# A scan layer whose output projection moves into the banks of the state sums, with its side work placed anew

### What is the reference?

```python
xs, z = split(einsum("blc,ec->ble", u, W_in), 2)          # D = 192 each
xc = silu(causal_conv(xs, conv_w, taps=3) + conv_b)
dt, Bm, Cm = split(einsum("bld,ed->ble", xc, W_x), [6, 16, 16])
delta = softplus(einsum("blr,dr->bld", dt, W_dt) + b_dt)
dA  = exp(delta[..., None] * A)                            # A = -exp(A_log), 16 states
dBu = delta[..., None] * Bm[:, :, None, :] * xc[..., None]
def step(h, inp):
    h = dA_t * h + dBu_t
    return h, einsum("bdn,bn->bd", h, C_t)
y = scan(step) + xc * D
out = einsum("bld,cd->blc", y * silu(z), W_out)            # added to the layer's input
```

### What does the change do?

The output projection of the chunk before writes to PSUM banks 0 and 1, which hold the state sums, once these are read; both halves run at step 4, and the skip product that opens the sums of a chunk moves to step 5. The gated product gets the last of the eight state slots as its place, and `xc` gets a second buffer. On ScalarE `copy_b` stands first in every step, ahead of the side work that stood in front of it at eight steps; the pieces of side work move to other steps, the SiLU is split in two, and so is the normalization. VectorE takes the statistics at step 6 and both additions of the result at step 4, and on TensorE and GpSimd the pieces move to match.

```diff
-        xc = sb("xc", [128, JB, T])
+        xc = sb("xc", [128, 2, JB, T])
...
+        gated = state[:, STATES - 1, :, :]
...
-        gated = sb("gated", [128, JB, T])
...
-                    if i in (9, 10, 11) and not last:
-                        spread_out(n + 1, i - 9)
-                    if i == 13 and not first:
+                    if i in (10, 11, 12) and not last:
+                        spread_out(n + 1, i - 10)
+                    if i == 7 and not first:
                         store(n - 1)
...
             def to_gated(n):
                 dve.wait_ge(gate_ready, n + 1)
                 dve.wait_ge(part_summed, (n + 1) * (N // 2))
-                v.tensor_tensor(gated[:], ps[:, 0:JB, :], slot(gate, n, 2).rearrange("p s j t -> p (s j) t"),
-                                ALU.mult).then_inc(gated_ready, 1)
+                v.tensor_tensor(gated, ps[:, 0:JB, :], slot_of(gate, n), ALU.mult).then_inc(gated_ready, 1)
 
             def to_result(n, half):
                 dve.wait_ge(projected, n * 2 + half + 1)
                 out = slot(tok, n, SLOTS)[:, :, :, 2 * half:2 * half + 2, :].rearrange("p s b i c -> p (s b) i c")
-                v.tensor_tensor(out, out, ps[:, BANK_7, 0:4 * C].rearrange("p (i b c) -> p b i c", i=2, b=2),
+                v.tensor_tensor(out, out, ps[:, half, 0:4 * C].rearrange("p (i b c) -> p b i c", i=2, b=2),
                                 ALU.add).then_inc(result_ready, 1)
...
                     if i == 3 and not first:
                         to_gated(n - 1)
+                    if i == 6 and not (isinstance(n, int) and n + 2 >= COUNT):
+                        statistics(n + 2)
                     scan(n, i, not last)
-                    if i == 8 and not (isinstance(n, int) and n + 2 >= COUNT):
-                        statistics(n + 2)
-                    if i == 8 and not first:
+                    if i == 4 and not first:
                         to_result(n - 1, 0)
-                    if i == 13 and not first:
                         to_result(n - 1, 1)
...
-            def normalize(m):
-                act.wait_ge(rstds_ready, m + 1)
-                wait_past(act, transposed, m * 2)
-                settle(act)
+            def normalize(m, b):
+                if b == 0:
+                    act.wait_ge(rstds_ready, m + 1)
+                    wait_past(act, transposed, m * 2)
+                    settle(act)
                 tokens = slot(tok, m, SLOTS).rearrange("p s b i c -> p (s b i) c")
-                for i in range(2 * PER):
+                for i in range(b * PER, (b + 1) * PER):
                     ins = s_.activation(normed[:].rearrange("p b i c -> p (b i) c")[:, i, :], tokens[:, i, :],
                                         ACT.Identity, bias=shift[:, i:i + 1], scale=rstds[:, i:i + 1])
-                ins.then_inc(normed_ready, 1)
+                    if i % PER == PER - 1:
+                        ins.then_inc(normed_ready, 1)
...
-            def silus(m):
+            def silu_of_xc(m):
                 act.wait_ge(raw_read, (m + 1) * 2 * JB)
-                wait_past(act, skipped, m)
-                s_.activation(xc[:], raw[:, 0, :, :], ACT.Silu).then_inc(xc_ready, 1)
-                s_.activation(slot(gate, m, 2).rearrange("p s j t -> p (s j) t"), raw[:, 1, :, :], ACT.Silu
-                              ).then_inc(gate_ready, 1)
+                wait_past(act, skipped, m - 1)
+                settle(act)
+                s_.activation(slot_of(xc, m), raw[:, 0, :, :], ACT.Silu).then_inc(xc_ready, 1)
+
+            def silu_of_gate(m):
+                s_.activation(slot_of(gate, m), raw[:, 1, :, :], ACT.Silu).then_inc(gate_ready, 1)
                 nc.scalar.preload_act_table_set("natural_log_exp_and_others")
...
+            to_raw(1, 0)
 
             def body(n, first, last):
                 more = not (isinstance(n, int) and n + 2 >= COUNT)
                 for i in range(N):
-                    if not last:
-                        if i == 0:
-                            to_raw(n + 1, 0)
-                        if i == 2:
-                            to_raw(n + 1, 3)
-                        if i == 4:
-                            to_raw(n + 1, 5)
-                        if i == 6:
-                            to_dbc(n + 1)
-                        if i == 7:
-                            to_v(n + 1, 1)
-                        if i == 8:
-                            to_e(n + 1, BLOCKS_1_2, 2)
-                        if i == 9:
-                            to_back(n + 1, BLOCK_0, 1)
-                    if i == 15 and more:
-                        to_u(n + 2, 1)
                     if i < N - 2:
                         copy_b(n, i + 2)
                     elif not last:
                         copy_b(n + 1, i + 2 - N)
+                    if not last:
+                        if i == 2:
+                            to_raw(n + 1, 3)
+                        if i == 3:
+                            to_raw(n + 1, 4)
+                        if i == 6:
+                            to_v(n + 1, 0)
+                        if i == 7:
+                            to_e(n + 1, BLOCK_0, 1)
+                        if i == 8:
+                            to_log(n + 1, BLOCK_0, 1)
+                        if i == 9:
+                            to_log(n + 1, BLOCKS_1_2, 2)
+                    if i == 5 and not last:
+                        silu_of_gate(n + 1)
                     if i in (10, 11, 12) and not last:
                         to_delta(n + 1, i - 10)
                     if i < N - 1:
                         if i == 1:
                             to_raw(n + 1, 2)
                         if i == 3:
-                            to_raw(n + 1, 4)
+                            to_raw(n + 1, 5)
                         if i == 4:
-                            silus(n + 1)
+                            silu_of_xc(n + 1)
+                        if i == 5:
+                            to_dbc(n + 1)
                         if i == 6:
-                            to_v(n + 1, 0)
+                            to_v(n + 1, 1)
                         if i == 7:
                             to_v(n + 1, 2)
-                            to_e(n + 1, BLOCK_0, 1)
                         if i == 8:
-                            to_log(n + 1, BLOCK_0, 1)
+                            to_e(n + 1, BLOCKS_1_2, 2)
                         if i == 9:
-                            to_log(n + 1, BLOCKS_1_2, 2)
-                        if i == 10:
+                            to_back(n + 1, BLOCK_0, 1)
                             to_back(n + 1, BLOCKS_1_2, 2)
-                    if i == 10 and more:
-                        guess_root(n + 2)
-                    if i == 12 and more:
-                        normalize(n + 2)
-                    if i == 14 and more:
-                        to_u(n + 2, 0)
+                    if more:
+                        if i == 9:
+                            guess_root(n + 2)
+                        if i == 11:
+                            normalize(n + 2, 0)
+                        if i == 12:
+                            normalize(n + 2, 1)
+                        if i == 13:
+                            to_u(n + 2, 0)
+                        if i == 14:
+                            to_u(n + 2, 1)
+                        if i == 15:
+                            to_raw(n + 2, 0)
 
...
+                pe.wait_ge(normed_ready, m * 2 + b + 1)
                 if b == 0:
-                    pe.wait_ge(normed_ready, m + 1)
-                    if not (isinstance(m, int) and m <= 2):
-                        pe.wait_ge(result_ready, m * 2 - 2)
                     wait_past(pe, delta_ready, m * JB)
                     wait_past(pe, dx_ready, m * JB)
...
             def skip(n):
                 wait_past(pe, gated_ready, n)
+                pe.wait_ge(result_ready, n * 2 + SEED)
+                settle(pe)
                 for j in range(JB):
-                    ins = t.matmul(ps[:, j, :], d_diag[:, j, :], xc[:, j, :], start=True, stop=False)
+                    ins = t.matmul(ps[:, j, :], d_diag[:, j, :], slot_of(xc, n)[:, j, :], start=True, stop=False)
                 ins.then_inc(skipped, 1)
...
                 pe.wait_ge(gated_ready, n + 1)
                 for i in range(2):
                     for j in range(JB):
-                        ins = t.matmul(ps[:, BANK_7, i * 2 * C:(i + 1) * 2 * C],
+                        ins = t.matmul(ps[:, half, i * 2 * C:(i + 1) * 2 * C],
                                        gated[:, j, :].rearrange("d (p i) -> d i p", i=PER)[:, 2 * half + i, :],
...
             def body(n, first, last):
                 more = not (isinstance(n, int) and n + 2 >= COUNT)
                 for i in range(N):
-                    if not last:
-                        if i == 0:
-                            project_in(n + 1, 1)
```

(82 more changed lines are left out.)

### Where does the old version spend its time?

The page is one execution under the profiler, slowest core; times in us unless marked ns, Lnnn a source line. Parts: engine busy times, 40 slices in busy tenths (PEclk is TensorE's granted clock), DMA queues, the critical chain, the costliest instruction groups (busy, mean ns, idle before and its releaser), DMA issues. The chain is left out here.

```text
span 10241.2 us, 158256 instructions
## 1 busy us (share of the span) xinstructions
PE 7837.9 (77%) x38534; PEld 3972.6 (39%) x38534; DVE 7679.8 (75%) x10627; ACT 5995.3 (59%) x9862; POOL 6242.1 (61%) x5957
## 2 busy tenths in 40 slices
PE   7999999997656777777777777777777777777665
PEld 5777777775432222222222222222222222222243
DVE  5555555555976888888888888888888888888798
ACT  3444444444656666666666666666666666666465
POOL 0111111113866777777777777777777777777788
PEclk9999999998768888888888888888888888888777
DMA  2112012201223343434343434343434343434322
GB/s 45 25 38 38 13 37 38 38 13 54 92 80 111 116 128 116 128 116 128 116 128 116 128 116 128 116 128 116 128 116 128 116 128 117 128 117 127 96 93 89
DMA packets 759906, 979.87 MB, mean 96 GB/s; under 512 B 295737, under 2 KB 394810, under 8 KB 759450
## 3 DMA queue, kind: packets, MB, share of 16 engines
q1 hardware_dynamic: 759450, 975.39, 33.2%
HBM read 664.61 MB, written 109.05 MB: 76 GB/s over the span
## 5 line engine op out<-in xcount | busy, mean ns | idle before, releaser
L1281 DVE TENSOR_TENSOR_SCAN mamba_state<-mamba_ps,mamba_carry,mamba_inflow 128x512 f32<-128x512 f32 x3072 | 3733.1, 1265 | 180.2 <-ACT mamba_ps L1418 179.2
L1560 POOL TENSOR_TENSOR mamba_state<-mamba_state,mamba_c_all 128x1536 f32<-128x1536 f32 x1024 | 3524.3, 3442 | 188.3 <-POOL mamba_carry L1555 188.3
L1418 ACT ACTIVATE mamba_ps<-mamba_spread,mamba_a_neg 128x512 f32 (+1 forms) x3072 | 1972.3, 682 | 896.8 <-DVE mamba_state L1281 886.7
L1265 DVE TENSOR_TENSOR mamba_inflow<-mamba_spread,mamba_ps 128x1024 f32<-128x1024 f32 x1024 | 1249.5, 1220 | 621.9 <-ACT mamba_ps L1407 538.6
L1649 PE MATMUL mamba_ps<-mamba_state,mamba_fold 128*64 128x512 f32 x6144 | 1676.1, 688 | 38.7 <-POOL mamba_state L1560 38.7
L482 POOL COPY conv_staged<-conv_wide 64x240 f32 x640 | 285.6, 446 | 2109.1 <-PE conv_ps L506 1711.0
L1539 POOL TENSOR_TENSOR mamba_inflow<-mamba_spread,mamba_b_all 128x512 f32<-128x512 f32 x1024 | 1303.5, 1273 | 2.3 <-DMA mamba_spread<-mamba_raw 2.3
L408 ACT ACTIVATE conv_slope<-conv_ps,conv_coef 128x500 f32<-128x500 f32 x960 | 730.7, 768 | 573.3 <-PE conv_ps L515 526.9
L283 DVE TENSOR_TENSOR conv_poly<-conv_ps,conv_slope 128x500 f32<-128x500 f32 x960 | 647.4, 678 | 536.4 <-ACT conv_slope L408 534.3
L1605 PE MATMUL mamba_ps<-mamba_u_t,mamba_w_taps 96*64 96x512 f32 x2304 | 887.3, 737 | 115.2 <-ACT mamba_raw L1363 112.8
L1555 POOL TENSOR_TENSOR mamba_carry<-mamba_state,mamba_ones 128x3 f32<-128x3 f32 x1024 | 200.9, 196 | 1255.1 <-DVE mamba_state L1281 1253.9
(11 more groups left out here) (127 smaller groups left out, 10723.5 us busy)
## 6 DMA issues: line engine op xcount, KB each, us to landing
mamba_b_all<-bc_rows SPq DMA_DIRECT2D x2048, 128.0 KB, 2.8
mamba_c_all<-bc_rows SPq DMA_DIRECT2D x2048, 128.0 KB, 2.8
mamba_spread<-mamba_raw SPq DMA_DIRECT2D x768, 256.0 KB, 4.1
mlp_tok<-x SPq DMA_DIRECT2D x256, 192.0 KB, 2.4
conv_raw<-in_x SPq DMA_DIRECT2D x16, 1536.0 KB, 16.0
conv_image<-in_x SPq DMA_DIRECT2D x32, 768.0 KB, 9.1
x<-conv_image SPq DMA_DIRECT2D x32, 768.0 KB, 7.7
x<-mlp_tok SPq DMA_DIRECT2D x128, 192.0 KB, 1.9
```

The costliest lines, as they stand in the source:

```text
L1265: v.tensor_tensor(inflow[:, i % 2, 0:DVE_J, :], spread_of(n, i % 2, 1)[:, 0:DVE_J, :], ps[:, B_BANK, :].unsqueeze(1).to_broadcast([128, DV ...
L1281: v.tensor_tensor_scan(state[:, i % STATES, j, :], ps[:, DECAY_BANK + j, :], inflow[:, i % 2, j, :], start, ALU.mult, ALU.add).then_inc(st ...
L1418: ins = s_.activation(ps[:, DECAY_BANK + j, :], spread_of(n, i % 2, 0)[:, j, :], ACT.Exp, scale=a_neg[:, j, i // 2:i // 2 + 1])
L1560: g_.tensor_tensor(state[:, i % STATES, :, :], state[:, i % STATES, :, :], c_all[:, i % C_SLOTS, :].unsqueeze(1).to_broadcast([128, JB, T] ...
```

### How long did it take before?

| what | us |
|---|---|
| time of the program, median of 3 | 10242.53 |
| time of the profiled execution | 10243.36 |
| its span in the profile | 10241.2 |
| one chunk of the scan layer (from one `u_tail` copy on ScalarE at 7010.83 to the next at 7113.23) | 102.4 |
| busy in the whole span: TensorE / VectorE / ScalarE / GpSimd | 7837.9 / 7679.8 / 5995.3 / 6242.1 |
| all 3072 scans on VectorE, busy / idle just before them | 3733.1 / 180.2 |
| all 1024 inflow products on VectorE, busy / idle just before them | 1249.5 / 621.9 |
| all 1024 products with C on GpSimd, busy | 3524.3 |

### What happened to the run time?

New time over old: 0.9601, so faster.

The changed kernel takes 9835.7 us (4 runs, 9822.26 to 9845.37) against 10244.54 us: a ratio of 0.9601, with a 95% interval of 0.9586 to 0.9615, 409 us less. All of it lies in the scan layer: from the start of the first scan to that of the last, 6516.5 us before (3135.8 to 9652.3) and 6104.1 us after (3149.5 to 9253.6). A chunk takes 95.4 us where it took 101.8 (6104.1 and 6516.5, each with the last scan's 1.3 us added, over 64).

A forecast was written before the change was run, and what follows sets the result against it. No engine is full: VectorE stops for a late ScalarE, and GpSimd sets the floor. Of 19.0 us idle per chunk 8.3 stay; 10.7 less over 64 chunks make 685 us, so 9560 us, 8 in 10 between 9380 and 9850.

The forecast's parts named there:

- What bounds the layer: Scan layer: no engine is full; VectorE and GpSimd pass each step between them, and VectorE stops whenever ScalarE comes late.
- GpSimd's floor: Scan layer: GpSimd's undisturbed steps follow at 5.07 us, 81.1 us per chunk; VectorE's bursts against it add about 1 us.
- The idle time before the inflow falls from 9.9 to about 2.5 us per chunk: VectorE before the inflow products: copy first, projection a step sooner and split SiLU cut 9.9 us per chunk to about 2.5.
- The idle time before the scans stays at about 3: VectorE before the scans: 2.9 us per chunk stays about 3 or a little more, side work standing between copy and decay.
- The fear that the copy's wait would come back there: Before the scans: side work waiting for TensorE returns the copy's wait, plus 1.5 us per chunk; about 10340 us; slower 0.08.
- The idle time before the delta products falls from 4.4 to 2 us per chunk: VectorE before the delta products: 4.4 us per chunk falls to 2, delta sums no longer behind a late softplus half.
- The idle time before the result additions vanishes: VectorE before the result additions: the 1.8 us of idle time per chunk vanishes.
- The predicted remainder: VectorE's idle time in the scan layer: about 8.3 of 19.0 us per chunk stay, 10.7 go.

### Why was the prediction right in its direction and too large in its gain?

The main cause of the measured gain is that ScalarE's copy of B, and the decays behind it, no longer stand behind work that waits for TensorE, and in the order in which the parts were added it has two of about equal size. In the old kernel with the copy moved to the front of every step and nothing else, the time fell from 10243.65 to 10038.4 us. Splitting the SiLU on top of that left 10033.6 us. Taking away the SiLU's wait for the skip product as well, by having that product one step earlier, gave 9824.8 us, the changed kernel's 9835.7 us within its runs. So the place of the copy brought 205 us, and a SiLU of xc that does not wait for TensorE 209 us more; in the change the second buffer of xc does the latter. That the buffer does it there is read from the trace (the wait before the first table load, 2.59 us in the old kernel with the copy first, is gone) and from the build-up; the changed kernel with a single buffer was not tried, nor was the early skip product without the split SiLU, so the 209 us may need both.

The sizes depend on that order: put back behind the side work in the changed kernel, the copy costs only 138 us (9973.6 us). Nor does the copy act before the inflow products alone. Of the idle time that it took away in the old kernel, 174 us lay there (621.9 to 447.5) and 109 us before the delta products (341.4 to 232.1), where VectorE waits for sums of softplus pieces that TensorE makes; 67 us came back before the scans.

Everything else in the change (projection and additions at step 4 in the banks of the sums, the input projection a step earlier, the halved normalization, the statistics) amounts to nothing in sum, since without it the time is the same. That is a sum of gains and losses, not a proof that each piece is idle. Against the old kernel with the copy first, the split SiLU and the early skip product, the changed one waits 198 us more before the delta products (428.5 and 230.8 us) and 150 us less before the scans (170.1 and 320.1). The loss has a cause that a run shows: with one late piece of the softplus put ahead, the changed kernel took 9673.2 us, 152 us less than that old one. So the rest of the change is worth about 150 us, once this piece no longer hides it.

Point by point:

- *What bounds the layer*: VectorE stopping for a late ScalarE, not a full engine. This held; the 409 us are the fall of VectorE's idle time, 19.0 to 12.4 us per chunk, and GpSimd's floor of 5.07 us a step was not reached (95.4 us per chunk, 16 steps of 5.07 us are 81.1). That floor is not the highest one: VectorE's own work takes 83.1 us of a chunk in both kernels.
- *The idle time before the inflow falls from 9.9 to about 2.5 us per chunk*: measured 2.3. This was the right mechanism and size. The prediction named the copy's order, the early projection and the split SiLU for it. Of these the order counts; the split behind a moved copy does not by itself (5 us); and the projection need not be early, as the old kernel with the copy first, the split and the early skip product has 152.0 us before the inflow, the changed one 156.7. What counts as much as the order, the freed SiLU of xc, was not named, so that the size came out is in part luck.
- *The idle time before the scans stays at about 3*: measured 2.2. The fear that the copy's wait would come back there did not come true in the change; it did in part in the old kernel, where the scans' idle time rose from 180 us in the whole program to 247 with the copy first alone, and to 423 with the SiLU split but not freed.
- *The idle time before the delta products falls from 4.4 to 2 us per chunk*: measured 6.0. This is the step that failed. The prediction took it that the delta sums, in which TensorE adds the pieces of the softplus, no longer stood behind a late half of it; the last piece of block 0 had in fact gone from ahead of the decays of step 9 to behind them, and the stop moved from the second delta product to the first, 5.14 us long. With that one piece put ahead again the changed kernel took 9673.2 us, 162 us less, and its delta products waited 2.0 us per chunk, which is the forecast; about half of what went there came back before the scans (101 of 186 us in a stretch of 5000).
- *The idle time before the result additions vanishes*: measured 1.8 us, as before. Both halves of the projection now follow each other in 6.77 us on TensorE, and the second addition waits 1.91 us for the second. With that addition moved behind the next product the time was 9827.5 us, no gain, since the scans then waited longer; so this miss did not cost what its size says.

The predicted remainder was 8.3 us per chunk (its terms of 2.5, 2, 0, 3 and 1 us add up to 8.5), the measured one 12.4. The difference of 4.1 us over 64 chunks is 262 us, and the prediction of 9560 us was 276 us too low: the delta term is 4.0 us too small and that of the results 1.8, while those of the inflow, the scans and GpSimd's floor are together 2.0 us too large. The measured 9835.7 us lie inside the stated range of 9380 to 9850, 14 us from its slow end, and that is in part luck: the 2.0 us too many, an estimated 128 us over 64 chunks, cover up part of the miss.

### What carries over to other kernels?

On an engine that works in order, put the instruction on which the busiest engine waits ahead of any that itself waits for a third engine, and then look at what the step before leaves: a wait at its end delays the first instruction of the next step as surely as one ahead of it. A wait for a buffer to be read (here `xc` by the skip product) is found only by asking what released the idle time, not by counting the work; splitting the work around the wait moved the stop (5.62 us at that place, as before), taking the wait away halved it (2.73 us). When pieces are placed anew, follow each chain from its first producer: one piece of the softplus put behind the decays cost 162 us, in a change that gained 409.

### What did the runs show of the hardware?

TensorE's granted clock raises the price of coming late. Three stretches of the changed kernel (us from to, length, then busy time and instructions of TensorE, its weight loads, VectorE, ScalarE and GpSimd, the granted clock, the DMA share and GB/s):

```profile
7029.00:7033.90 4.90, 0.04 (x2) 0.00 (x0) 4.76 (x5) 4.90 (x9) 4.72 (x4) 0.84 0.46 166
7033.90:7039.00 5.10, 5.08 (x6) 2.17 (x7) 1.99 (x2) 1.68 (x4) 4.67 (x6) 0.50 0.32 109
7041.80:7045.40 3.60, 3.54 (x8) 1.44 (x8) 3.47 (x4) 1.50 (x3) 2.24 (x2) 1.00 0.00 0
```

The first delta sum, for which TensorE had been idle for 4.9 us, took 6.3 us (7033.93 to 7040.20), of which the stretch to 7039.00 ran at a granted clock of 0.50, the lower level of 1.2 GHz; the second, at 1.00, that is 2.4 GHz, took 3.7 us (7041.86 to 7045.54). So part of the 162 us that came back with the last softplus piece of block 0 put ahead is clock, as far as these rows tell: there TensorE was idle for only 1.16 us, and the same sum took 3.7 us at a granted clock of 1.00 (7012.01 to 7015.70). No run sets this part apart. The Trainium skill, page "TensorE: Matmul & The Clock Gate", Part 1, says that "the default state is throttled, and activity releases the throttle"; these rows agree, with 0.50 behind the idle stretch and 1.00 once the engine had worked.

A change of activation table cost ScalarE 1.28 us and no more: in the old kernel with the copy first, the SiLU split and the skip product a step earlier the load starts at 7091.99, and the SiLU at 7093.28. The Trainium skill, page "ScalarE: Activation LUTs", section "What ACT_TABLE_LOAD costs", has the same load at about 1283 ns, but adds a drain of about 1380 ns to each switch; here the decays end at 7091.97 (7090.06 and 1.91 us), 0.02 us ahead of the load, so no drain shows and the measurement decides.
